# Slot block of a two-layer decoder kernel: weights transposed and folded in the attention before it, stages interleaved over pairs, first attention prologue reordered

## What was changed

The tiles of the slot block are allocated before `attention0`. The small tensors of the block are loaded there, and in its last batch (r = 1 to 7) and in its tail the weights are transposed, pairs 0 to 2 are normalised, and the slot mean, the bias of the hidden layer and gh are computed. wv and wo are multiplied into one matrix wvo, and bv and bo into one row, so that each pair has one product where it had two with a copy between. The tail of the last batch goes in two halves over two banks. In `slots0` only the last pair is normalised, and each engine runs a hand-ordered list in which the stages of different pairs interleave; the weight split goes in six chunks, high parts on ScalarE and low parts on VectorE, none on GpSimd. The bias of the n gate is added by a product with the identity on TensorE. The prologue of `attention0` has k_parts and q_parts twice (in memory shared with the second attention's split weights), so the high parts of batch n wait for the transfers of batch n-2 only; the projection of q for batch 1 moves ahead of the first scores, and GpSimd issues two transfers that ScalarE issued.

```diff
+        TURNS = [(slot["w1T"], [w1[:, c * P:(c + 1) * P] for c in range(2 * DC)])]
+        for dst, src, rows in ((slot["wihT"], wih, 6), (whhT, whh, 6), (woT, wo_s, DC)):
+            tilesT = [src[:, r, c * P:(c + 1) * P] for c in range(DC) for r in range(rows)]
+            for i in range(0, len(tilesT), 4):
+                TURNS.append((dst[:, i * P:(i + 4) * P], tilesT[i:i + 4]))
+        TURNS.append((hsT, [slot["hs"][:, c * P:(c + 1) * P] for c in range(DC)]))
+        NTURN = len(TURNS)
...
-        k_parts = sb("a_k_parts", [P, 2, DC * T], F32R)
-        q_parts = sb("a_q_parts", [P, 2, DC * T], F32R)
+        k_parts, q_parts = (part(0, 2048 * i, 2048).rearrange("p (a b n) -> p a b n", a=2, b=2) for i in range(2))
...
+            place(pool, q_parts, q_stack, Q_ROWS[2:], 0, 0, s["first_q"])
             pool.wait_ge(s["k_lo"], 1)
-            for i, part in K_ROWS:
-                for e in range(HP):
-                    pool.dma_start(k_stack[64 * e + DK * i:64 * e + DK * i + DK, 0, 4:8, :].bitcast(F32),
-                                   k_parts[64 * e:64 * e + 64, part, T:2 * T].bitcast(F32)).then_inc(s["first"], DMA)
+            place(pool, k_parts, k_stack, K_ROWS, 1, 0, s["first_k"])
...
             def high(n, projected, parts, bank, bias, done):
 
                 act.wait_ge(s[projected], n + 1)
-                wait(act, s["stack0"], HALF * n)
-                wait(act, s["stack1"], HALF * n - HALF // 2)
-                if isinstance(n, int) and n == 1:
-                    act.wait_ge(s["first"], HALF // 2)
+                wait(act, s["stack0"], HALF * (n - 1) - 2 * DMA)
+                wait(act, s["stack1"], HALF * (n - 1) - HALF // 2)
+                if isinstance(n, int) and n == 2:
+                    act.wait_ge(s["first_k"], 6 * DMA)
+                    act.wait_ge(s["first_q"], 2 * DMA)
...
+                    if r % 2 and not more:
+                        weight_out(r - 1)
...
+                    if not more:
+                        if r in (2, 4, 6):
+                            weight_out(r - 1)
+                        if r in (4, 5):
+                            slot_norm(r - 4)
+                        if r == 6:
+                            slot_small()
+                            slot_apply(0)
+                        if r == 7:
+                            slot_apply(1)
+                            slot_norm(2)
...
+            weight_out(NTURN - 2)
             out_bias(B - 2)
             residual(B - 2)
+            slot_mean()
+            dve.wait_ge(s["wT"], NTURN + 1)
+            nc.vector.tensor_copy(slot["w2T"], pV[:, 0:NS]).then_inc(s["wT_dve"], 1)
             divide(B - 1, 0)
-            divide(B - 1, 1)
-            out_bias(B - 1)
-            residual(B - 1)
+            divide(B - 1, 1, out_bank(1))
+            dve.wait_ge(s["c1"], 1)
+            nc.vector.scalar_tensor_tensor(out=slot["bias1"], in0=pV[:, 0:1], scalar=1.0 / NS, in1=slot["b1"],
+                                           op0=ALU.mult, op1=ALU.add).then_inc(s["bias1"], 1)
+            slot_apply(2)
+            slot_hidden()
+            out_half(0)
+            out_half(1)
+            dve.wait_ge(s["gh"], 2)
+            nc.vector.tensor_tensor(slot["gh_n"], flat(pS[:, 1, :, :])[:, 0:D], slot["gh_n"], ALU.add).then_inc(s["gh_sb"], 1)
+            dve.wait_ge(s["bvo"], 1)
+            nc.vector.tensor_tensor(slot["bvo"], pV[:, 0:D], slot["bvo"], ALU.add).then_inc(s["bvo"], 1)
...
+            def fold_values():
+
+                for d in range(DC):
+                    for k in range(DC):
+                        last = nc.tensor.matmul(pK[:, d * D:(d + 1) * D], wv_s[:, k, d * P:(d + 1) * P], woT[:, k * D:(k + 1) * D],
+                                                start=(k == 0), stop=(k == DC - 1))
+                last.then_inc(s["wvo"], 1)
+                pe.wait_ge(s["bvx"], 1)
+                pe.wait_ge(s["bias1"], 1)
+                for k in range(DC):
+                    last = nc.tensor.matmul(pV[:, 0:D], bv_rows[:, k, :], woT[:, k * D:(k + 1) * D], start=(k == 0), stop=(k == DC - 1))
+                last.then_inc(s["bvo"], 1)
...
             project_k(1, 1, pP, (s["xT_lo"], 1))
+            project_q(1, pK, (s["k_lo"], 1))
             scores(0, 0, 0)
-            project_q(1, pK, (s["k_lo"], 1))
             scores(0, 0, 1)
             scores(0, 0, 2)
             pe.wait_ge(s["pick"], 1)
             pe.wait_ge(s["vb"], 1)
+            turn_max(0, 0)
             scores(0, 0, 3)
-            turn_max(0, 0)
             pe.wait_ge(s["k_lo"], 2)
             in_order(pe, batch)
             group(B - 1, 1, 3)
-            turn_out(B - 1, 1, 0)
-            turn_out(B - 1, 1, 1)
-            turn_norm(B - 1)
-            out_project(B - 1)
+            weight_turn(NTURN - 2)
+            weight_turn(NTURN - 1)
+            last_turn_out(0)
+            last_turn_out(1)
+            pe.wait_ge(s["wT_dve"], (NTURN - 1) // 2)
+            nc.tensor.transpose(pV[:, 0:NS], w2, ident[0:NS, 0:NS]).then_inc(s["wT"], 1)
+            pe.wait_ge(s["wT_act"], (NTURN + 1) // 2)
+            slot_hidden(0)
+            last_turn_norm(0)
+            last_turn_norm(1)
+            slot_bias()
+            last_out_project(0)
+            last_out_project(1)
+            slot_hidden(1)
+            fold_values()
...
-            pool.wait_ge(s["raw_hi"], 2)
-            nc.gpsimd.tensor_tensor(w1_lo[:, :, INNER:3 * INNER], raw1[:, :, INNER:3 * INNER],
-                                    w1_hi[:, :, INNER:3 * INNER].bitcast(F32), ALU.subtract).then_inc(s["raw_lo"], 1)
...
+            x_out(0)
+            x_out(1)
+            gelu(0)
+            x_out(2)
+            gelu(1)
+            x_out(3)
+            gelu(2)
+            gelu(3)
+            exps(0)
+            exps(1)
+            high(0)
+            high(1)
+            exps(2)
+            high(2)
+            high(3)
+            exps(3)
...
+            def low(i):
+
+                lo, hi = CHUNKS[i]
+                dve.wait_ge(s["raw_hi"], i + 1)
+                nc.vector.scalar_tensor_tensor(out=w1_lo[:, :, lo:hi], in0=raw1[:, :, lo:hi], scalar=DH ** -0.5 if hi <= INNER else 1.0,
+                                               in1=w1_hi[:, :, lo:hi].bitcast(F32), op0=ALU.mult, op1=ALU.subtract).then_inc(s["raw_lo"], 1)
+
+            norm_last()
+            norm_apply(3)
+            logits_out(0)
+            top_eight(0)
+            logits_out(1)
+            top_eight(1)
+            logits_out(2)
+            top_eight(2)
+            weights(0)
+            logits_out(3)
+            weights(1)
+            top_eight(3)
+            slot_means(0)
+            weights(2)
+            slot_means(1)
+            weights(3)
+            slot_means(2)
+            gate_input(0)
+            low(0)
+            slot_means(3)
+            low(1)
+            gate_input(1)
+            candidate(0)
+            low(2)
+            gate_input(2)
+            candidate(1)
+            new_slots(0)
+            low(3)
+            gate_input(3)
+            candidate(2)
...
-            def project_values(p):
+            def project_out(p):
                 pe.wait_ge(s["snewT_sb"], p + 1)
-                for c in range(DC):
-                    for k in range(DC):
-                        last = nc.tensor.matmul(ps[:, 4 + p, c * P:(c + 1) * P], wvT[:, k * D + c * P:k * D + (c + 1) * P], snewT[:, p, k * P:(k + 1) * P],
-                                                start=(k == 0), stop=(k == DC - 1))
-                last.then_inc(s["valT"], 1)
-
-            def project_out(p):
-                pe.wait_ge(s["valT_sb"], p + 1)
                 for k in range(DC):
-                    last = nc.tensor.matmul(ps[:, p, 0:D], valT[:, p, k * P:(k + 1) * P], woT[:, k * D:(k + 1) * D], start=(k == 0), stop=(k == DC - 1))
+                    last = nc.tensor.matmul(ps[:, p, 0:D], snewT[:, p, k * P:(k + 1) * P], wvo[:, k * D:(k + 1) * D], start=(k == 0), stop=(k == DC - 1))
                 last.then_inc(s["val"], 1)
...
+            turn_x(0)
+            turn_x(1)
+            hidden(0)
+            turn_x(2)
+            hidden(1)
+            logits(0)
+            turn_x(3)
+            hidden(2)
+            logits(1)
+            hidden(3)
+            logits(2)
+            logits(3)
+            gather(0)
+            turn_alpha(0)
+            gather(1)
+            turn_alpha(1)
+            turn_gi(0)
+            gather(2)
+            turn_alpha(2)
+            gates_of(0)
+            turn_gi(1)
+            gather(3)
+            turn_alpha(3)
+            gates_of(1)
+            turn_gi(2)
...
+            mixture(6)
+            mixture(7)
```

More of the change, by code:

```diff
@@ L97, in by_twos, with attention0 @@
     batch(B - 1, 1, False, True)
-def attention0(nc, a, x_sb, ident, gates, gru):
+def attention0(nc, a, x_sb, ident, gates, gru, slot, xn1, shared):
     ctx, sems = ExitStack(), []
@@ L113, in attention0 @@
```

(129 more changed lines are left out.)

501 lines of the change are left out of this document (234 added, 267 removed).

## The program it belongs to

```python
x = x + tanh(g_xattn[0]) * attention16(layernorm(x), ctx_1024)
x = x + tanh(g_ffn[0]) * slots(layernorm(x))          # 64 slots, top 8
...
def slots(x):
    S = broadcast(slot_init * slot_scale)             # the same for every batch
    h = gelu(concat(x, mean(S)) @ w1.T + b1)          # 128 wide
    route_logits = (h @ w2.T + b2) / (abs(tau) + 0.1)
    alpha = softmax over the top 8 of route_logits, zero elsewhere
    gi = (alpha^T x) / (alpha.sum over tokens + 1e-8)
    gx = gi @ gru_wih.T + gru_bih                     # r, z and n parts
    gh = S @ gru_whh.T + gru_bhh
    r, z = sigmoid(xr + hr), sigmoid(xz + hz)
    n = tanh(xn + r * hn)
    S_new = (1 - z) * n + z * S
    return (alpha @ (S_new @ wv.T + bv)) @ wo.T + bo
```

## Where the time went without the edit

| what | value |
|---|---|
| time, median of 3 runs | 954.78 us (954.57 to 954.9) |
| the profiled execution | 955.44 us, span 953.6 us |
| PE, DVE, ACT, POOL busy | 846.5, 704.8, 505.9, 98.9 us |
| mean granted TensorE clock | 0.931 of full speed |
| PE busy in the 10th to 14th of 40 slices, tenths | 6 5 7 7 3 |
| PEclk in the same slices, tenths | 6 7 6 8 7 |

### Profiler output for the unedited kernel

The page is one execution under the profiler, slowest core; times in us unless marked ns, Lnnn a source line. Parts: engine busy times, 40 slices in busy tenths (PEclk is TensorE's granted clock), DMA queues, the critical chain, the costliest instruction groups (busy, mean ns, idle before and its releaser), DMA issues. The chain is left out here.

```text
span 953.6 us, 16759 instructions
## 1 busy us (share of the span) xinstructions
PE 846.5 (89%) x5559; PEld 677.7 (71%) x5559; DVE 704.8 (74%) x1588; ACT 505.9 (53%) x1068; POOL 98.9 (10%) x166
## 2 busy tenths in 40 slices
PE   4799999986577389999999999999899999998767
PEld 4677777654345268888888878888788888886323
DVE  4578878735665658888788778797688787875586
ACT  3366666642343146556556546556455555554764
POOL 3010010000400000010000000000000000000456
PEclk9599999996768799999999999999999999999887
DMA  7332222405000410000000000000000000000002
GB/s 145 110 110 91 98 97 68 150 1 189 0 1 0 101 53 12 1 1 12 1 12 1 1 14 1 1 12 1 3 12 1 1 1 2 1 1 1 1 1 89
DMA packets 37857, 33.33 MB, mean 35 GB/s; under 512 B 10225, under 2 KB 36529, under 8 KB 37521
## 3 DMA queue, kind: packets, MB, share of 16 engines
q1 hardware_dynamic: 37424, 31.76, 11.0%
q0 software_dynamic: 192, 0.39, 0.3%
q10 hardware_dynamic: 160, 0.13, 0.1%
HBM read 17.59 MB, written 2.10 MB: 21 GB/s over the span
## 5 line engine op out<-in xcount | busy, mean ns | idle before, releaser
L1410 ACT ACTIVATE c_probs<-c_pS,c_neg_max 128x512 f32<-128x512 f32 x128 | 88.2, 689 | 113.9 <-DVE c_neg_max L1554 113.9
L1554 DVE TENSOR_REDUCE c_neg_max<-c_pS 128x1 f32<-128x512 f32 x128 | 88.3, 690 | 66.7 <-PE c_pS L1811 64.8
L494 DVE TENSOR_REDUCE a_neg_max<-a_pS 128x2 f32<-128x512 f32 x128 | 82.4, 686 | 17.2 <-PE a_pS L645 16.7
L1549 DVE TENSOR_TENSOR c_pT_lo<-c_pT,c_pT_hi 128x512 fp32r<-128x512 f32 x128 | 87.1, 681 | 3.2 <-ACT c_pT_hi L1418 3.2
L356 ACT ACTIVATE a_probsT<-a_pT 128x512 f32<-128x512 f32 x128 | 69.6, 597 | 33.9 <-PE a_pT L661 33.0
L1828 PE MATMUL c_pO<-c_pT_hi,c_v_hi 128*128 128x256 f32 x256 | 77.5, 303 | 3.1 <-DVE c_pT_lo L1549 3.1
L1818 PE MATMUL c_pT<-ident,c_probs 128*128 128x128 f32 x512 | 77.4, 274 | 0.3 <-DVE c_probs L1561 0.3
L1818 PEld LDWEIGHTS c_pT<-ident,c_probs 128*128 128x128 f32 x512 | 64.3, 142 | 18.3 <-DVE c_probs L1561 0.8
L1418 ACT CAST c_pT_hi<-c_pT 128x512 fp32r<-128x512 f32 x128 | 74.0, 579 | 0.0
L1828 PE MATMUL c_pO<-c_pT_hi,c_v_lo 128*128 128x256 f32 x256 | 72.0, 281 | 0.0
L1828 PE MATMUL c_pO<-c_pT_lo,c_v_hi 128*128 128x256 f32 x256 | 72.0, 281 | 0.0
(11 more groups left out here) (372 smaller groups left out, 2177.0 us busy)
## 6 DMA issues: line engine op xcount, KB each, us to landing
a_q_stack<-a_q_parts SPq DMA_DIRECT2D x94, 64.0 KB, 2.6
a_k_stack<-a_k_parts SPq DMA_DIRECT2D x90, 64.0 KB, 2.6
a_ctx_in<-in_ctx_dram SPq DMA_DIRECT2D x8, 256.0 KB, 2.7
x_sb<-in_x_dram SPq DMA_DIRECT2D x8, 256.0 KB, 3.1
b_raw<-in_L_xattn_Wkv_dram SPq DMA_DIRECT2D x1, 2048.0 KB, 11.2
ctx_in<-in_ctx_dram SPq DMA_DIRECT2D x8, 256.0 KB, 2.7
out_dram<-x_sb SPq DMA_DIRECT2D x8, 256.0 KB, 2.2
b_raw<-in_L_xattn_Wq_dram SPq DMA_DIRECT2D x1, 1024.0 KB, 6.8
```

What stands on the lines that cost most here:

```text
L494: nc.vector.tensor_reduce(neg_max[:, r // 2 % 2, :, e, r % 2], pS[:, e, :, :], AX_X, ALU.max, negate=True).then_inc(s["max"], 1)
L1410: nc.scalar.activation(probs[:, u % 2, :], pS[:, u % 2, :], ACT.Exp, bias=neg_max[:, u % 4:u % 4 + 1], accum_out=sums[:, u % 4:u % 4 + 1]) ...
L1549: nc.vector.tensor_tensor(pT_lo[:, u // 2 % 2, :, half], pT[:, u % 2, :].rearrange("p (t q) -> p t q", q=P), pT_hi[:, u // 2 % 2, :, half] ...
L1554: nc.vector.tensor_reduce(neg_max[:, u % 4:u % 4 + 1], pS[:, u % 2, :], AX_X, ALU.max, negate=True).then_inc(s["max"], 1)
```

## Forecast, written ahead of the run

The prediction took no single engine to bound the slot block, a sequence of stages each leaving the others idle. Sum: 955 - 39 (block) + 7 (first attention's end) - 5 (prologue) = 918 us, range 904 to 931.

## Timing with the edit

The edit saved 3.5% of the run time.

The changed kernel takes 921.25 us (920.19 to 922.22), the kernel before, run beside it, 954.84 us (954.57 to 955.45): a ratio of 0.965 [0.9636, 0.9664], 33.6 us less. The profiled execution has a span of 920.4 us where it was 953.6, and a mean granted TensorE clock of 0.956 of full speed where it was 0.931. Times of whole kernels are medians of executions in the fast state; one execution in a slow state (2036.38 us, of the run without the products in the tail) is not counted.

What follows compares the result with a forecast made beforehand.

Steps and rivals of the forecast that it cites:

- Block: Slot block: three terms together take 39 us off its 102 us, leaving a block of some 63 us.
- Weight preparation: Slot block, stretch up to the hidden gates (216.83 to 235.70): it leaves the block, so about 19 us go.
- GpSimd's subtraction: Slot block: without GpSimd's low weights, the 5.30 us product on neg_top takes a fraction of a microsecond; 5 us go.
- interleaving the pairs and dropping one product: Slot block: this, with the dropped product's copy, fills part of TensorE's idle time; 15 of the remaining 78 us go.
- Last batch and tail: First attention: transposes and copies mostly fit the last batch; hidden gates and value-weight fold lengthen the tail; 7 us added.
- Prologue: Start of the first attention: two staging buffers and the earlier projection take 5 us off.
- The case for slower: Whole kernel: denser TensorE stream granted the low clock throughout, TensorE becomes the bound, about 962 us; chance of slower 0.03.

## Looking back

### Why the time came out near the forecast, and which reason was wrong

The forecast was 918 us; measured were 921.25 us against 954.84. The main cause of the gain is the slot block, which fell from 102.24 to 62.68 us because work left it and because VectorE no longer ran beside GpSimd's large subtraction. Interleaving the pairs, as the change does it, gave nothing.

- **Block, predicted 39 us less, measured 39.6.** The sum was right, one of its three terms was not. Weight preparation: 18.9 us of the old block (216.83 to 235.70) by the trace, and none of it is left in the changed block; no run puts it back. GpSimd's subtraction: I took 5 us off for the product on neg_top (four values per partition), which VectorE finished only when GpSimd did; with a memset of zeros in place of that subtraction, the kernel before was 5.6 us faster and the block 5.5 us shorter, though the memset cost VectorE some 3 us of its own.
- **The step that failed is the 15 us estimated for interleaving the pairs and dropping one product.** I took idle TensorE time as time that interleaving would fill. With the changed kernel's stages run one after the other over the pairs, it took 918.82 us and the block 61.60, not 15 us longer. What stood in that place: the normalisation of three pairs done ahead, 8.8 us of the block (with it put back, the block took 71.45 us); and the output stage with one product in place of two, 3.3 us by the traces alone (14.4 to 11.1).
- **About 2 to 4 us of the block stay open:** 40.6 us between the old block and the changed one with its stages one after the other, less 18.9, 5.5, 8.8 and 3.3, leave 4.1; with 7.6 for the subtraction (what the old block lost from the hidden gates on, where the memset no longer disturbs) they leave 2.0. It is a sum of lengths and not one measurement: the 18.9 us of preparation also held the normalisation of pair 0. Copies of x and the clock changed as well, and no run separates them. Moving ScalarE's part of the weight split behind the hidden stage gave the old block nothing (98.07 us, against 96.73 without the move).
- **Last batch and tail, predicted 7 us more, measured 12.2 (27.67 to 39.90 us).** I counted the hidden gates, the fold and some transposes, and not the normalisation that moves there as well. That accounts for 7.4 of the 12.2: with it back in the block, this stretch took 32.50 us. By subtraction the other 4.8 are weight preparation, hidden gates and fold; with the products and sums of the gates and the fold left out, the stretch took 2.6 us less. Part of the cost comes by VectorE's order: a division of 0.42 us, for which TensorE waits, stood behind a weight copy and statistics (0.69 and 1.40 us), and TensorE waited 2.66 us. With the division ahead of these two, the stretch took 36.08 us, 3.8 less, and the kernel 916.98. So normalising ahead moves 8.8 us out of the block and 7.4 into the attention; the kernel with the normalisation back in the block took 920.98 us, the same.
- **Prologue, predicted 5 us less, measured 6.3.** ScalarE no longer waits for the stack transfers. With the waits of a single pair of staging buffers, it waited 9.69 us for them and the kernel took 928.62 us, 7.4 more. The order has a smaller part: with both pairs and the old order the first shifted scores came at 31.73, between 35.56 and 29.27, and the kernel took 922.92, not clearly more; the new order with a single pair's waits gained nothing (36.59).
- **The case for slower, that TensorE would be held at the low clock,** did not come: the block's clock is 0.89 of full speed, and TensorE works 48.3 us in it where it worked 69.3.
- **Sum.** The errors are -0.6 in the block, +5.2 in the attention, -1.3 in the prologue and +0.4 behind them: 3.7 us, against 3.25 measured. The block's total came out right by luck, since normalising ahead, to which the forecast gave no term, stood in for the interleaving. The attention's 5.2 us too many are in part the price of that same move.

### What to carry to other kernels

Idle time of an engine need not be what interleaving gains: ask which wait ends last in the stage, and try the stages in plain order too; here plain order with ScalarE's exponentials ahead of its spare work, and the division ahead, gave 911.85 us against 921.25. When work is moved into a stretch whose engines are free on average, put it behind the short operations for which another engine waits: here a division of 0.42 us stood behind over 2 us of such work in VectorE's list, and TensorE waited 2.66 us. Keep large subtractions off GpSimd while VectorE has short operations on the path: a memset in place of the one in the old block made the kernel 5.6 us faster.

### What the runs showed of the hardware that I had not expected

GpSimd's operations stopped some of VectorE's until they ended and left others alone. With two 1024-wide subtractions of the changed kernel's weight split on GpSimd (4.76 us), a pair of VectorE's products on two SBUF tiles took 4.01 us, where it takes 0.49, and ended 0.15 us after GpSimd did. In the same run, also beside such subtractions, a sum with one input in PSUM kept its 0.69 us and a reduction its 0.42:

```profile
246.87 0.42 DVE L1194 TENSOR_REDUCE b_sum_top<-b_ex_top 128x4 f32<-128x256 f32 x1
...
262.01 0.69 DVE L1214 TENSOR_TENSOR b_xT<-b_ps,s_gh_rz 128x512 f32<-128x512 f32 x1
```

The Trainium skill, page "SBUF — State Buffer", section "Who interferes with whom", says that VectorE and GpSimd share one pair of ports under an exclusive lock, that a VectorE instruction with two SBUF inputs contends there with a GpSimd instruction that reads SBUF, and that a reduction, or an instruction with at most one SBUF input outside the modes that use both ports, does not. These rows agree. It also says that an operation of the form tensor_scalar can enter such a mode and then contend. Which mode an operation ran in, no row shows; that one was stopped, the kernel before does. There the product on four values per partition that took 5.30 us ended at 256.20, and GpSimd's subtraction of 8.82 us at 256.18, while VectorE's replacements just ahead of it kept their 0.21 us each:

```profile
247.36 8.82 POOL L888 TENSOR_TENSOR w_lo<-b_raw,w_hi 128x4096 fp32r<-128x4096 f32 x1
...
250.78 0.21 DVE L984 MATCH_REPLACE8 b_lm<-b_top,b_lm 128x64 f32<-128x64 f32 x1
```

With that subtraction left out the product took 0.22. The memset of 128x4096 that stood for it, which reads nothing, stopped such operations too: four normalising ones together took 4.53 us beside its 3.51, where they took 1.38.

Leaving work out can cost much of what it saves. Without the hidden gates and the fold, the last stretch of the attention took 2.6 us less in the profiled execution, but the slot block took 65.10 us in place of 62.68, with a granted clock of 0.83 in its first 10 us in place of 1.00; the kernel took 920.41 us, against 921.25. Another execution took 916.82, so the loss need not come each time. And the other way round, ten transposes of the identity before TensorE's waits in the old hidden stage raised the clock from 0.68 to 1.00 in a window of 10 us, and a group of four products there went from 3.60 to 1.96 us, while the block did not get shorter in the profiled execution (98.59 us, against 98.07). That execution was the slowest of its five, and the medians are 948.13 us with the transposes and 951.0 without, so whether they gain time stays open.
